# Weights laid out by kernel(), a setup for the first batch alone, roots on GpSimd and ranks from sorted keys in a two-layer attention and expert kernel

## The diff under test

The host function hands over eight arrays instead of sixteen: context and weights come transposed, chunked and concatenated, so the kernel loads them with few transfers straight into the tiles that matmuls read, and the transposes and copies of weights are gone. The setup normalises and routes the first batch, then starts the dense stage; the other three batches are normalised, transposed and routed during batch 0. A reciprocal root was an integer seed and three Newton steps on VectorE; it is one power on GpSimd, asked for and awaited through semaphores. Some scale-and-shift operations and copies go from VectorE to ScalarE. The rank of a token in an expert's list was read by 16 masked sums per batch; now the running count starts at 1024 e + 1 for expert e, so that one product and a sort of 8 give expert and rank together. The dense stage's loop is unrolled, with 4 gate banks instead of 3, down matmuls 3 chunks behind instead of 2, and scatters spread over chunks of this and the next batch. Zero fills of the slot lists follow the loads. The routed experts load gate and up weights as one array.

```diff
-MAXIMA0 = [1, 1, 1, 1, 2, 1, 1, 1, 1, 1, 1, 1, 1, 2]
-FINISH = 5
-MAXIMA = [0, 0, 0, 1, 0, 1, 2, 1, 1, 0, 0, 1, 2, 1]
+GU = KH * 2 * P
+BANKS = 4
+AHEAD = 3
+RANK_BITS = 10
+TOPK_SETUP = 2
+ROUNDS = [[0, 0, 1, 1, 1, 1, 1, 1, 1, 0, 0, 1, 0, 0],
+          [1, 0, 1, 0, 1, 1, 1, 0, 1, 0, 1, 1, 1, 1],
+          [1, 0, 1, 0, 1, 1, 1, 0, 1, 0, 1, 1, 1, 1],
+          [1, 0, 1, 1, 1, 1, 1, 0, 1, 0, 2, 1, 0, 0]]
...
# SyncE
+            for i, (c0, c1) in enumerate(GU_PARTS):
+                dma(w_gu[:, c0:c1, :, :, :].rearrange("p c k g f -> p c (k g f)"),
+                    gu_d[c0:c1].rearrange("c p f -> p c f"), ld_gu[i])
+                if i == 0:
+                    dma(w_dn[:, :, :].rearrange("p c h -> p (c h)"), dn_d, ld_dn)
+            def load_weights(p, a):
+                dma(w1_pair(a), w1_d[bass.ds(p, 1)].rearrange("a q f -> (a q) f"), ld_w1[a])
+                dma(wd_sb[:, a, :, :].rearrange("p n h -> p (n h)"),
+                    wd_d[bass.ds(p, 1)].rearrange("a f h -> (a f) h"), ld_w1[a])
             sp.wait_ge(zeros_ready, 2)
...
# GpSimd
+            def rsqrt(i, dst, src):
+                pool.wait_ge(var_ready, i + 1)
+                pool.tensor_tensor(dst, src, neg_half[:, 0:src.shape[1]], ALU.pow).then_inc(rsq_ready, 1)
+            for b in range(B):
+                if b == 1:
+                    pool.wait_ge(zero_fill, 16 * FILLS)
+                for c in range(NCH):
+                    if c >= NSH:
...
+                        scaled(b * NCH + c)
+                    if b > 0 and c in (1, 3):
+                        rsqrt(4 + 2 * (b - 1) + (c == 3), sm[:, 0, :], vt[:, c // 2, :])
+                    if b > 0 and c == 11:
                         pool.wait_ge(slot_ready, b)
+                    if b > 1 and c < NSH:
+                        send(b - 2, done, done + 2)
+                        done += 2
+                    elif b > 1 and done < TPB * K1 and c < 11:
+                        send(b - 2, done, done + 1)
+                        done += 1
...
+                    if b > 0 and c >= 11:
+                        send(b - 1, done, done + 1)
+                        done += 1
...
# TensorE
-            def transpose_weights(g):
...
+            turn_xn(0)
+            similarity(2)
+            similarity(3)
+            pe.wait_ge(simt_ready, 2)
+            pe.wait_ge(ld_small, 16)
+            logits0(0)
+            pe.wait_ge(adj_ready, TILES)
+            for g in range(B * NCH):
+                b, c = divmod(g, NCH)
+                gate_up(g)
+                if g >= AHEAD:
+                    down(g - AHEAD)
+                if b == 0:
+                    if c == 2:
+                        pe.wait_ge(combx_ready, 1)
+                        turn_comb(0)
+                    if c == 6:
+                        for v in range(1, B):
+                            turn_xn(v)
...
# VectorE
-            def rsqrt(s, y, var, v, t):
-                s.link(dve.tensor_scalar(v, var, EPS, None, ALU.add))
-                s.link(dve.tensor_scalar(y.bitcast(I32), v.bitcast(I32), 1, None, ALU.logical_shift_right))
...
-                for _ in range(3):
-                    s.link(dve.scalar_tensor_tensor(out=t, in0=y, scalar=-0.5, in1=y, op0=ALU.mult, op1=ALU.mult))
-                    s.link(dve.tensor_tensor(t, t, v, ALU.mult))
-                    s.link(dve.scalar_tensor_tensor(out=y, in0=t, scalar=1.5, in1=y, op0=ALU.add, op1=ALU.mult))
...
+            def ask_root(v, var):
+                dve.tensor_scalar(v, var, EPS, None, ALU.add).then_inc(var_ready, 1)
...
+            def find_slots(q):
+                now = slice(q * TPB, (q + 1) * TPB)
                 dve.wait_ge(rank_done, q + 1)
-                for t in ts:
-                    for k in ks:
-                        s.add(dve.scalar_tensor_tensor(out=junk[:, t * K1 + k, :], in0=iota64[:, :],
-                                                       scalar=i8f[:, t, k:k + 1],
-                                                       in1=bank[5][:, (2 + t) * E1:(3 + t) * E1],
-                                                       op0=ALU.is_equal, op1=ALU.mult, accum_out=rk[:, t, k:k + 1]))
+                s.link(dve.tensor_tensor(keyed[:, :, :].rearrange("p t e -> p (t e)"), bank[5][:, 2 * E1:(2 + TPB) * E1],
+                                         chosen[:, :, :].rearrange("p t e -> p (t e)"), ALU.mult))
+                s.link(*[dve.max(top_key[:, t, :], keyed[:, t, :]) for t in range(TPB)])
+                s.link(dve.tensor_scalar(key_i[:, :, :], top_key[:, :, :], -1.0, None, ALU.add))
+                s.link(dve.tensor_scalar(exp_i[:, :, :], key_i[:, :, :], RANK_BITS, None, ALU.logical_shift_right))
...
+            s.link(coefs_n(2, 0, TPB))
+            for j in range(TPB):
+                normal(j)
...
+            topk_round(0, 0)
+            coefs1(3, TPB, TILES).then_inc(coef1_ready, 1)
+            route_in(1, 0, TPB)
+            for b in range(1, B):
+                dve.wait_ge(aff1_ready, TPB * b)
+                s.add(mix1(b))
+                if b == 1:
+                    route_out(1, 0, TPB)
...
```

More of the change, by code:

```diff
@@ L353, in build, with gu_part, rows_of @@
         block = es.enter_context(nc.Block())
[L355 to L384, removed]
+        GU_PARTS = [(0, 3), (3, 7), (7, NCH)]
+        def gu_part(c):
+            return [i for i, (c0, c1) in enumerate(GU_PARTS) if c0 <= c < c1][0]
+        def rows_of(c):
+            return SHARED[c] if c < NSH else P
         @block.sync
@@ L390, in dma @@
                 return sp.dma_start(dst, src).then_inc(s, 16)
-            dma(ctx_sb[:, :, :], ctx512.rearrange("b (t p) d -> p (b t) d", p=P), ld_ctx)
+            dma(ctxT[:, :], ctxT_d, ld_ctx)
             for b in range(B):
[L394 to L407, removed]
+                dma(x1[:, b * TPB:(b + 1) * TPB, :].rearrange("p t h -> p (t h)"), xp_d[b], ld_x[b])
@@ L422, in one @@
                 return v[bass.ds(p, 1)].rearrange("a q n f -> (a q) n f")
-            def load_weights(p, a):
-                for g in range(2):
-                    dma(w1_sb[:, a, :, g, :], one(w_dram[g], p), ld_w1[a])
-                dma(wd_sb[:, a, :, :], one(wd_dram, p), ld_w1[a])
             def load_rows(p, a):
@@ L638, in _ @@
-            i.then_inc(qkw_tr, 1)
-            pe.wait_ge(ctxT_ready, 2)
-            for j in range(TILES):
-                i = pe.matmul(bank[7][:, j:j + 1], ctxT[:, j * P:(j + 1) * P], w_ij[:, 0:1], start=True, stop=True)
+                i = pe.matmul(bank[4][:, j:j + 1], ctxT[:, j * P:(j + 1) * P], w_i, start=True, stop=True)
             i.then_inc(si_done, 1)
-            pe.wait_ge(wij_ready, 2)
             for h in range(2):
-                pe.matmul(bank[4 + h][:, :], wj_b[:, :], ctxT[:, h * 512:(h + 1) * 512], start=True, stop=True)\
+                pe.matmul(bank[h][:, :], wj_b, ctxT[:, h * 512:(h + 1) * 512], start=True, stop=True)\
@@ L699, in _, with similarity @@
-            for g in range(FIRST_GROUPS):
-                transpose_weights(g)
-            pe.wait_ge(qkT_ready, 4)
-            for b in range(B):
+            for h in range(2):
+                for n in (1, 0):
+                    pe.matmul(bank[(6 if n else 2) + h][0:D, :], wqkT[:, n, :], ctxT[:, h * 512:(h + 1) * 512],
+                              start=True, stop=True).then_inc(qk_done, 1)
+            def similarity(b):
+                pe.wait_ge(qkT_ready, 2 if b < 2 else 4)
+                if b == 0:
+                    pe.wait_ge(si_ready, 1)
@@ L703, in _, with turn_xn @@
                 for t in range(TPB):
                     j = b * TPB + t
-                    i = pe.matmul(bank[4 + b][:, t * N:(t + 1) * N], qT[:, j * P:(j + 1) * P],
+                    i = pe.matmul(sim_bank[b][:, t * N:(t + 1) * N], qT[:, j * P:(j + 1) * P],
                                   kT[:, b * N:(b + 1) * N], start=True, stop=True)
                 i.then_inc(sim_done, 1)
-            for g in range(FIRST_GROUPS, 8):
-                transpose_weights(g)
-            for b in range(B):
+            def turn_xn(b):
@@ L717, in _ @@
                                          xn[:, b * TPB + t, k * P:(k + 1) * P], ident[:, :])
                 i.then_inc(xn_tr, 1)
-                for g in range(8 + 2 * b, 10 + 2 * b):
-                    transpose_weights(g)
-            pe.wait_ge(xnT_ready, B)
-            for j in range(TILES):
-                for k in range(KH):
-                    i = pe.matmul(bank[4][:, j * E0:(j + 1) * E0], xnT[:, k, j * P:(j + 1) * P], gate0T[:, k, :],
-                                  start=(k == 0), stop=(k == KH - 1))
@@ L727, in _, with logits0 @@
-            i.then_inc(lg0_done, 1)
-            for g in range(8 + 2 * B, GROUPS):
-                transpose_weights(g)
-            def gate_up(b, c, first):
-                m = SHARED[c] if c < NSH else P
-                if not (first and c < 3):
-                    pe.wait_ge(hid_ready, b * NCH + (c - 1 if c < 2 else c - 2))
```

(204 more changed lines are left out.)

866 lines of the change are left out of this document (340 added, 526 removed).

## The computation

```python
x = x + 0.6*sigmoid(si[:,None] + sj[None,:] + b) + 0.4*layernorm(x)      # si, sj = ctx @ W
x = x + sum_e combine[t,e] * down_e(silu(gate_e x_n) * up_e x_n) + shared # x_n = layernorm(x), top 2 of 8 experts
x = x + (1-g)*layernorm(x) + g*sym(sigmoid(sim) * (sim >= 76th largest of its row))   # sim = ctx Wq (ctx Wk)^T
x = top-8-of-64 experts of layernorm(x): down_e(silu(gate_e) * up_e), weighted
```

## The kernel as it stood

| what | value |
|---|---|
| median of three timings | 499.8 us (496.33 to 500.64) |
| profiled execution | 501.38 us, its span 499.6 us |
| busy, share of the span | TensorE 75%, VectorE 65%, ScalarE 32%, GpSimd 34% |
| mean granted TensorE clock | 0.891 |
| DMA | 94.22 MB, 54605 packets, of them 34864 under 2 KB |

### Profiler output for the unedited kernel

How to read it: one execution, slowest core, us unless ns; L and a number is a source line. 1 busy time by engine, 2 the same in 40 slices (tenths; PEclk the granted TensorE clock), 3 DMA queues, 4 the chain that set the end, 5 groups by cost and what they waited for, 6 DMA issues and landing times.

```text
span 499.6 us, 8018 instructions
## 1 busy us (share of the span) xinstructions
PE 375.3 (75%) x2259; PEld 321.6 (64%) x2259; DVE 326.9 (65%) x1252; ACT 160.1 (32%) x349; POOL 169.6 (34%) x202
## 2 busy tenths in 40 slices
PE   5999899978896799797142969999999889950000
PEld 4379788857675677696032959899999779840000
DVE  2937998889787978635756535577567454678323
ACT  2455411112011201020022626666666545630000
POOL 2000022121375137524727400000005350777673
PEclk9999999999999989899555889999999999995555
DMA  7999999900021002101205498999999999963234
GB/s 203 201 364 424 426 426 423 287 3 1 25 95 49 0 21 95 54 1 42 94 32 156 140 265 241 281 268 290 287 284 284 305 292 285 293 185 91 84 102 142
DMA packets 54605, 94.22 MB, mean 189 GB/s; under 512 B 7208, under 2 KB 34864, under 8 KB 51248
## 3 DMA queue, kind: packets, MB, share of 16 engines
q1 hardware_dynamic: 47840, 76.01, 49.5%
q0 software_dynamic: 6288, 17.83, 10.9%
q10 hardware_dynamic: 448, 0.03, 0.1%
HBM read 46.67 MB, written 47.19 MB: 188 GB/s over the span
## 4 chain that ended last, share of the span: by engine, by line
PE 35%; DVE 20%; POOL 14%; DMA 14%; issue 11%; SPq 4%; ACT 1%; POOLq 1%; DVEq 0%; ACTq 0%
PE bank L737 8%; DMA slots_out<-w_gu 7%; PE bank L873 6%; PE bank L747 5%; SPq L390 4%; DMA slots_in<-rows,slot 3%; POOL slots_in L541 3%; DVE simw L1124 3%; PE bank L844 3%; POOL raw_gu L580 3%; PE bank L861 3%; DMA raw_gu<-ffn_gate_up_weights_dram 3%; PE bank L862 3%; DVE v L1123 3%; PE bank L863 3%
## 5 line engine op out<-in xcount | busy, mean ns | idle before, releaser
L737 PE MATMUL bank<-xnT,w_gu 128*128 128x256 f32 (+3 forms) x448 | 108.2, 385 | 6.3 <-DVE hid L1176 5.3
L737 PEld LDWEIGHTS bank<-xnT,w_gu 128*128 128x128 f32 (+1 forms) x448 | 84.2, 191 | 20.0 <-issue 4.4
L861 PE MATMUL bank<-xsT_hi,w_hi 128*96 128x192 f32 x256 | 70.7, 276 | 10.5 <-DVE xsT_lo L1402 10.5
L524 POOL TENSOR_TENSOR silu_c<-silu,comb_b 128x256 f32<-128x256 f32 x44 | 31.9, 730 | 131.0 <-ACT silu L977 107.4
L747 PE MATMUL bank<-w_dn,hid 128*128 128x256 f32 (+1 forms) x224 | 60.7, 395 | 18.3 <-DVE hid L1176 18.3
L541 POOL DMA_INDIRECT slots_in<-rows,slot x64 | 64.0, 1000 | 28.2 <-issue 15.8
L1402 DVE TENSOR_TENSOR xsT_lo<-bank,xsT_hi 128x384 fp32r<-128x384 f32 x64 | 35.4, 553 | 55.0 <-ACT xsT_hi L1018 54.8
L873 PE MATMUL bank<-raw_gu,w_dn 96*96 96x256 f32 x256 | 67.4, 385 | 0.3 <-DVE w_dn L1414 0.2
L863 PE MATMUL bank<-xsT_hi,w_lo 128*96 128x192 f32 x256 | 66.7, 261 | 0.0
L862 PE MATMUL bank<-xsT_lo,w_hi 128*96 128x192 f32 x256 | 66.7, 260 | 0.0
L977 ACT ACTIVATE silu<-bank 128x256 f32<-128x256 f32 (+1 forms) x56 | 21.3, 383 | 140.1 <-PE bank L737 140.1
(11 more groups left out here) (220 smaller groups left out, 582.9 us busy)
## 6 DMA issues: line engine op xcount, KB each, us to landing
slots_out<-xn_all SPq DMA_DIRECT2D x12, 1024.0 KB, 26.8
w_gu<-slots_in SPq DMA_DIRECT2D x32, 384.0 KB, 4.3
slots_out<-w_gu SPq DMA_DIRECT2D x32, 384.0 KB, 5.0
slots_in<-xn_all SPq DMA_DIRECT2D x11, 1024.0 KB, 20.4
raw_gu<-in_L_ffn_w_gate_dram SPq DMA_DIRECT2D x32, 192.0 KB, 4.3
raw_gu<-in_L_ffn_w_up_dram SPq DMA_DIRECT2D x32, 192.0 KB, 4.7
raw_gu<-in_L_ffn_w_down_dram SPq DMA_DIRECT2D x32, 192.0 KB, 5.5
raw_gu<-ffn_gate_up_weights_dram SPq DMA_DIRECT2D x16, 176.0 KB, 9.1
```

The lines of the kernel that those rows point to most:

```text
L524: pool.tensor_tensor(silu_c[:, c % 3, :], silu[:, c % 3, :], comb_b[:, :], ALU.mult).then_inc(scaled_ready, 1)
L737: i = pe.matmul(gu_bank[c % 3][0:m, gu * N:(gu + 1) * N], w_gu[:, c, k, gu, 0:m], xnT[:, k, bass.ds(b * N, N)], start=(k == 0), stop=(k == ...
L861: pe.matmul(o, high, xsT_hi[:, n, k, :], start=(k == 0), stop=False)
```

## Measured

Change in run time: -6.9%.

The changed kernel takes 463.98 us (median; 462.71 to 466.68), the kernel before 498.63 us in the same series. The ratio is 0.9313, with a 95% interval of 0.9287 to 0.9338: 34.7 us are gone. The profiled execution took 465.93 us, its span is 464.2 us.

What follows compares the result with a forecast made beforehand. The prediction took the dense stage to be bound by a setup of weight loads, transposes, copies and routing, then by TensorE idling while VectorE is busy. Sum: 499.8 - 27 - 18 - 1 - 4 = 450 us, range 434 to 468.

Steps and rivals of the forecast that it cites:

- an earlier start of the dense stage: Setup: weights arrive laid out and only the first batch is routed beforehand; batch 0 ends at 66 us, 27 us earlier.
- shorter batches behind it: Dense stage, batches 1 to 3, 147 us: work taken off VectorE, scatters spread, one more bank; bound near 25 us, 18 taken.
- The first gate and up matmul, put at 57.0 us: Kernel before: the dense expert stage was taken to start at 57.0 us, when the setup lets this matmul run.
- The row of 7.1 us: Setup of the kernel before: read as TensorE's transposes of the raw weights, 7.1 us in one row, which would go.
- as if started at 23 us: Dense stage: estimated to flow as if started at 23 us, with batch 0 ending at 66 us.
- The 6 us of work that moved into batch 0: Batch 0: about 6 us of transposes and logits of the other batches would move into it.
- The rival that was named: Dense batches: GpSimd's single order holds up VectorE and TensorE, 60 us a batch, about 506 us; slower had chance 0.03.
- One more bank ahead: Dense stage, batches 1 to 3: one more bank ahead, counted within the 18 us gain without a size of its own.
- The tail: After the batches: the short tail, the last batch's scatters and the gathers stay as they are, 1 us.
- The routed experts: Routed experts: TensorE's direct waits are small; larger packets for weights may save 4 us.

## Looking back

### Why the prediction was right, and where its steps were off

The prediction was 450 us with a range of 434 to 468; the kernel took 463.98 against 498.63 us before, 4 us inside the range's upper end. The direction and the two main sources were right: an earlier start of the dense stage (forecast 27 us) and shorter batches behind it (18 us). The gain was 34.7 us instead of 50.

The main cause of the measured outcome is that the dense stage starts earlier and that its batches then wait less for VectorE. Measured at the down matmul of chunk 2 of each batch, batch 0 comes 19.8 us earlier (63.85 to 44.06 us), batch 0 gives 6.1 back, and from there to the first routed expert 15.3 us are gained (170.2 to 154.9 us). In the two full steps between batches 1, 2 and 3 TensorE's idle time fell from 8.3 to 1.6 and from 8.5 to 5.3 us; its waits for VectorE's product, 20.1 us before (from 80 to 208 us), are gone. The weights' layout put alone into the kernel before made it 9.8 us faster (498.49 to 488.68 us); the roots put back on VectorE in the changed kernel cost 6.1 us (470.06 us). What each of the other pieces of relief is worth, the ranks from sorted keys, the scale-and-shift operations on ScalarE and the new order of the rounds, was not run by itself.

The start was the term that was mis-sized: forecast 27 us by the end of batch 0, measured 13.7 (19.8 less 6.1).

- The base was read wrongly. The first gate and up matmul, put at 57.0 us, was the third chunk: the trace of before has the gates of two chunks already at 51.48 us, while the routing still ran.
- The row of 7.1 us that was counted as transposes of the weights is the similarity matmul of the attention layer (queries by keys, kT and qT). The change keeps it: 7.19 us before, 7.56 us after. The transposes of the weights are other rows, 14.2 us of TensorE's busy time.

TensorE in the kernel before:

```profile
28.32 7.19 PE L705 MATMUL bank<-kT,qT 64*128 64x256 f32 x16
...
51.48 3.69 PE L737 MATMUL bank<-xnT,w_gu 128*128 128x256 f32 x16 [0.93 <-DVE w_dn L375]
```

- The estimate that the stage would flow "as if started at 23 us" was made up of VectorE's, GpSimd's and ScalarE's steps and left out TensorE. In the trace TensorE works without a gap from 4.87 us, its clock at the lower of its levels until about 34.5 us: matmuls of 256 columns took twice as long there (3.71 us for eight records) as afterwards (1.73 us). Worked back from the down matmul at 44.06 us, six chunks of gates at 1.73 us and two down steps of 0.86 put the start at 32.0 us. The same working for the kernel before, with five chunks of gates, gives 53.5 us. So the start moved by 21.5 us and not by the 34 between 57 and 23: 9 us of the difference lie in the new start, 3.5 in the base. The sixth chunk of gates ahead of that down matmul, 1.7 us, makes 19.8 of 21.5.
- With fourteen matmuls of ones ahead of the first load, in the execution that was profiled, the higher level was there by 6.3 us, the first gate matmul came at 19.4 instead of 29.2 us, and that execution took 450.9 us; others of the same kernel took 459.8 to 465.5 us. So the changed kernel's setup is bound by TensorE and its level. Once that limit was gone, the chain of waits to the first down matmul ran through ScalarE from 9.3 to 23.0 us, so the next limit is not far behind. "TensorE: Matmul & The Clock Gate" in the Trainium skill (Part 1) says of the direction: throttled is the default, activity releases it. The trace agrees in the direction, but here nearly 30 us of the setup's matmuls without a gap passed before the level rose.
- The 6 us of work that moved into batch 0 were right: batch 0 to batch 1 took 43.6 instead of 37.5 us.

The batches came out nearly as forecast, 15.3 us with the tail against 18 and 1, but not as argued, and the nearness is in part luck. VectorE's busy time fell from some 41 to 29 us a batch; two other things, one of them counted as a gain, ate part of what that gave.

- The rival that was named, GpSimd with roots, scaling and scatters in one order, is in the trace: in batches 2 and 3 its first root stood in front of four scatters, GpSimd sat idle for 6.1 us before it, and in batch 2 the first scaling came 5 us late. The root put behind those scatters took the step from batch 2 to 3 from 47.6 to 42.1 us and the kernel to 457.56 us. About half of these 5.5 us is TensorE's clock: after its wait of 5.28 us the next gates ran at the lower level, and the same records took 42.28 instead of 39.37 us. "TensorE: Matmul & The Clock Gate" in the Trainium skill states in its first table, in the row on queue depth, that GpSimd's queue is strictly first in, first out. The trace agrees: nothing behind the root was issued in those 6.1 us.
- "One more bank ahead" was counted as a gain. With the deeper line of down matmuls it was a loss: with three banks and the down matmuls two chunks behind, as before, the changed kernel took 454.77 us, 9.2 us less. The trace puts it down to the batch's sum, from which the chain through both roots to the next transposes starts: it is ready a chunk sooner, and TensorE's wait of 12.2 us at the end of that chain is gone. The two losses lie on the same chain, so 6.4 and 9.2 us may not be added.

The tail was forecast at 1 us; the last batch and the tail together gave 3.9 us.

The routed experts gave 6.6 us instead of 4 (220.3 to 213.7 us from their first transposes to the last gather), but not by the larger packets: with the old loads put back the stretch took 214.2 us and the kernel 465.94 us. In profiled executions of the changed kernel and its variants the stretch ranges from 211.3 to 216.4 us, in two with the old setup it took 218.7 and 220.3. What shortened it stays open.

### What to carry to other kernels

When work is taken out of a setup, ask which engine works there without a gap, and read at which of its levels TensorE's matmuls run before sizing the gain: here TensorE's matmuls at the lower level outlasted the steps of the other engines that the estimate had counted. When an operation moves to another engine, look at what stands ahead of it and behind it in that engine's order; here a root that waited 6 us for its input held up four scatters and the scaling behind them. Count what a wait costs twice: once as idle time, and once in the slower matmuls behind it if TensorE's clock falls. A deeper pipeline also delays the end of the sum, so look first whether a chain starts from that sum.

### What the hardware showed

TensorE was busy without a gap from 4.87 us on and its clock still rose only at about 34.5 us, shortly after the gate matmuls began; with fourteen matmuls of 128 x 128 ahead it had risen by 6.3 us. The granted clock of the changed kernel's stretch from 0 to 35 us reads 1.00 all the same, so the level had to be read off the durations. After a wait of 5.28 us within the dense stage the next gate chunk took 3.62 us instead of 1.89, and the granted clock of the step around it reads 0.93.

A power of 128 x 2 elements took GpSimd 0.70 to 0.74 us, one of 128 x 6 1.32 us; a scatter of 128 rows took about 1.0 us, and the next began about 1.28 us after its start.
